# A two-layer graph attention kernel: z's first group and the second wqk in later steps of the first stage, output stores behind the transpositions in the last stages

### What does this kernel compute?

```python
mask = rel_edges == 0                       # (8, 1024, 1024)
for k in range(2):
    q = jnp.einsum('bnd,fd->bnf', x, Wq[k]) + bq[k]      # 128 features
    kk = jnp.einsum('bnd,fd->bnf', x, Wk[k]) + bk[k]
    scores = jnp.einsum('bof,bif->boi', q, kk) / SCALE
    scores = jnp.where(mask, -10000000000.0, scores)
    attn = jax.nn.softmax(scores, axis=2)
    attn = jnp.where(mask, 0.0, attn)
    ctx = jnp.einsum('boi,bid->bod', attn, x)
    ctx = jnp.einsum('bnd,ed->bne', ctx, Wc[k])
    x = layer_norm(x + ctx, ln_g[k], ln_b[k])
```

### What was edited?

In the first stage, the group `("z", 0, 0)` moves from step 0 to the front of step 1, and `("wqk", 1, 0)` from step 1 to step 2, between q's second group and wc's. The list has as many groups as before. For the last pair alone, SyncE issues a step's output store behind the step's transpositions instead of ahead of them; the other pairs store in `transfers`, which is as it was.

```diff
-    FIRST_SCHEDULE = [[("reach", 0, 0), ("z", 0, 0)],
-                      [("z", 1, 0), ("z", 2, 0), ("wqk", 1, 0), ("z", 3, 0), ("peak", 1, 0)],
-                      [("q", 1, 0), ("wc", 1, 0)], [("xT", 0, 1), ("xT", 1, 1)], [("xT", 2, 1), ("xT", 3, 1)],
+    FIRST_SCHEDULE = [[("reach", 0, 0)],
+                      [("z", 0, 0), ("z", 1, 0), ("z", 2, 0), ("z", 3, 0), ("peak", 1, 0)],
+                      [("q", 1, 0), ("wqk", 1, 0), ("wc", 1, 0)], [("xT", 0, 1), ("xT", 1, 1)], [("xT", 2, 1), ("xT", 3, 1)],
                       [("z", 0, 1), ("z", 1, 1)], [("q", 0, 1)], [("k", 0, 1), ("k", 1, 1)]]
...
             def step(p, last, g):
                 s, t = g // TILES, g % TILES
+                for j, of in halved_in(last, g):
+                    turn_x(p, last, of, j)
+                if exists(p, last, g - 1) and not (last and g - 1 == LATE):
+                    transpose(p, g - 1)
                 for side, j in stores_in(g) if last else []:
...
                     sp.dma_start(out_v[p * 2 + side, j],
                                  nodes[made][:, 2 * j:2 * j + 2, :]).then_inc(stored[made][j], 16)
-                for j, of in halved_in(last, g):
-                    turn_x(p, last, of, j)
-                if exists(p, last, g - 1) and not (last and g - 1 == LATE):
-                    transpose(p, g - 1)
                 if not last:
                     transfers(p, g)
```

### What did one profiled run look like?

The page is one execution under the profiler, slowest core; times in us unless marked ns, Lnnn a source line. Parts: engine busy times, 40 slices in busy tenths (PEclk is TensorE's granted clock), DMA queues, the critical chain, the costliest instruction groups (busy, mean ns, idle before and its releaser), DMA issues.

```text
span 695.3 us, 14755 instructions
## 1 busy us (share of the span) xinstructions
PE 684.4 (98%) x5101; PEld 502.3 (72%) x5101; DVE 626.6 (90%) x1295; ACT 512.9 (74%) x840; POOL 489.8 (70%) x809
## 2 busy tenths in 40 slices
PE   8899999999999999999999999999999999999996
PEld 6577767777776777767777776777767777776765
DVE  6899989999998998999999998899989989888897
ACT  6877897767777788776777778877686777777661
POOL 4997766677667676677667667667767667667686
PEclk9999999999999999999999999999999999999999
DMA  9886899899999999789999798898999985586474
GB/s 334 293 190 157 180 238 193 183 181 208 220 200 216 194 189 241 159 198 214 209 219 215 185 196 211 190 208 182 210 213 177 249 176 121 116 147 127 108 151 122
DMA packets 351298, 134.15 MB, mean 193 GB/s; under 512 B 325492, under 2 KB 342904, under 8 KB 351224
## 3 DMA queue, kind: packets, MB, share of 16 engines
q1 hardware_dynamic: 350768, 132.41, 86.5%
q0 software_dynamic: 160, 0.52, 0.2%
q10 hardware_dynamic: 296, 0.26, 0.1%
HBM read 43.52 MB, written 8.39 MB: 75 GB/s over the span
## 4 chain that ended last, share of the span: by engine, by line
PE 95%; DVE 2%; issue 1%; DMA 1%; ACT 1%; POOL 0%; POOLq 0%; DVEq 0%; ACTq 0%
PE proj_ps L1121 23%; PE ctx_ps L1256 16%; PE ctx_ps L1257 16%; PE ctx_ps L1258 16%; PE scores_ps L1227 8%; PE scores_ps L1221 8%; PE scores_ps L1222 8%; PE ctx_ps L1121 1%; DMA landing<-halves 1%; DVE halves L1003 1%; PE scores_ps L1273 0%; PE proj_ps L1162 0%; DVE masked_scores L994 0%; ACT probs_ps L767 0%; DVE y L1030 0%
## 5 line engine op out<-in xcount | busy, mean ns | idle before, releaser
L1256 PE MATMUL ctx_ps<-z,landing 128*128 128x256 f16 x1024 | 279.1, 273 | 1.0 <-DVE y L1030 0.6
L1257 PE MATMUL ctx_ps<-z,landing 128*128 128x256 f16 x1024 | 279.1, 273 | 0.0
L1258 PE MATMUL ctx_ps<-z,landing 128*128 128x256 f16 x1024 | 279.1, 273 | 0.0
L994 DVE CUSTOM_DVE_ANT_0 masked_scores<-scores_ps,penalty 128x1024 f32<-128x1024 f32 x128 | 156.0, 1218 | 30.3 <-PE scores_ps L1227 28.8
L767 ACT ACTIVATE probs_ps<-masked_scores,exp_bias,minus_scale 128x1024 f32<-128x1024 f32 x124 | 149.8, 1208 | 4.2
L1003 DVE SCALAR_TENSOR_TENSOR halves<-probs_ps,halves 128x1024 f16<-128x1024 f32 x124 | 151.1, 1219 | 0.0
L646 POOL TENSOR_TENSOR var_eps<-moments,eps 128x1 f32<-128x1 f32 x124 | 28.1, 227 | 150.1 <-DVE moments L1052 150.1
L787 ACT ACTIVATE halves<-probs_ps 128x1024 f16<-128x1024 f32 x124 | 125.7, 1014 | 2.2
L1256 PEld LDWEIGHTS ctx_ps<-z,landing 128*128 128x128 f16 x1024 | 100.2, 98 | 19.7 <-DVE y L1030 0.9
L1257 PEld LDWEIGHTS ctx_ps<-z,landing 128*128 128x128 f16 x1024 | 100.2, 98 | 18.0
L1258 PEld LDWEIGHTS ctx_ps<-z,landing 128*128 128x128 f16 x1024 | 100.2, 98 | 11.6
(11 more groups left out here) (150 smaller groups left out, 1047.8 us busy)
## 6 DMA issues: line engine op xcount, KB each, us to landing
adj_in<-in_adj SPq DMA_DIRECT2D x56, 512.0 KB, 4.7
nodes<-in_x SPq DMA_DIRECT2D x32, 256.0 KB, 3.5
out<-nodes SPq DMA_DIRECT2D x31, 256.0 KB, 2.9
nodes<-in_adj SPq DMA_DIRECT2D x8, 512.0 KB, 6.8
landing<-halves SPq DMA_TRANSPOSE x127, 3.8
xT<-x_halves SPq DMA_TRANSPOSE x56, 3.9
landing<-in_L_gnn_Wc SPq DMA_DIRECT2D x2, 256.0 KB, 5.0
gain<-in_L_gnn_ln_g POOLq DMA_DIRECT2D x1, 256.0 KB, 6.4
```

Source lines behind the costliest of these rows:

```text
L994: nc.vector.tensor_tensor_reduce(out=masked_scores[:, :], in0=scores_ps[:, :], in1=penalty[s % 2][:, t, :], scale=-1.0 / SCALE, scalar=3e3 ...
L1256: nc.tensor.matmul(ps, high, zz[:, i, 0, :], start=i == 0, stop=False)
L1257: nc.tensor.matmul(ps, high, zz[:, i, 1, :], start=False, stop=False)
L1258: done = nc.tensor.matmul(ps, low, zz[:, i, 0, :], start=False, stop=i == TILES - 1)
```

### How fast was the old version?

| | |
|---|---|
| time, median of 3 runs | 697.3 us (697.24, 697.3, 1469.97) |
| the profiled execution: its own time | 697.29 us |
| the profiled execution: its span | 695.3 us |
| TensorE busy (PE) | 684.4 us, 98% |
| VectorE busy (DVE) | 626.6 us, 90% |
| ScalarE busy (ACT) | 512.9 us, 74% |
| GpSimd busy (POOL) | 489.8 us, 70% |
| TensorE on the chain that ended last | 95% |
| granted TensorE clock, mean | 0.998 of full speed |

### Faster or slower?

New time over old: 1.0016, so close to no change.

The changed kernel takes 698.17 us (median of 20 runs, 697.66 to 700.01), the kernel before 697.25 us (median of 20). The ratio is 1.0016 with a 95% interval of 1.0009 to 1.0023: 1.1 us slower (0.6 to 1.6). The ratio and this difference go by means (698.42 against 697.29 us); the medians lie 0.9 us apart. One of the 20 executions of before, 1469.97 us, stands in its median alone and in neither the mean nor the ratio.

What follows compares the result with a forecast made beforehand. TensorE was taken to bound the kernel (684.4 of 695.3 us busy), so only its idle time counts. The sum was 697.3 + 1.0 - 0.4 = 697.9 us, with 8 in 10 between 696.6 and 698.9.

Steps and rivals of the forecast that it cites:

- the first term: First stage: chunk transposes of the fourth step start about 1.0 us later, and TensorE, running without a gap, never regains it.
- the second term: Last stage: with stores behind the transpositions, TensorE's wait for one stretched transposition should go, -0.4 us.
- The earlier second scores: First stage, second step: without z's group ahead, scores start when the first mask pass ends, 0.6 us earlier.
- 0.3 at the softmax: Second step: the last z group, and the softmax behind it, move by -0.6 + 1.31 - 0.44 = +0.3 us.
- 0.7 at the chunk transposes: Third step: wqk's split puts 0.74 us more on VectorE ahead of the fourth step's chunk transposes, counted as 0.7.
- The step that failed: Last stage: a store in flight probably stretched one transposition to 5.3 us; moving stores saves TensorE's 0.4 us wait.
- a possible exception: Last stage: the stores' new overlap falls where the landing has slack, except for the last transposition; no size given.
- The other side: Earlier second scores and first transposition pull the start forward 0.6 us, wqk's split hides in VectorE's idle time: 696.3 us.

Runs made afterwards that it cites:

- the long execution: Profiled execution of the kernel with only the first stage's new order, SyncE's stores as before: 699.63 us, the longest of its eleven; that kernel's median is 697.94 us.

### Why was the prediction right?

The forecast was 697.9 us, a loss of 0.6 us made of +1.0 in the first stage and -0.4 in the last; measured were 698.17 us and a loss of 1.1 us (0.6 to 1.6) by the means, 0.9 by the medians. The direction and the first term held; the second term did not, and the range (696.6 to 698.9) was wide enough to hold its error.

**The main cause is z's first group in the second step's list.** Of its 1.31 us, 0.72 filled a wait of TensorE for the first mask pass; moved away, it leaves that wait open. With that move alone the kernel took 697.92 us against 697.23 (ratio 1.0014, interval 1.0005 to 1.0022), and in its trace the sixth step's scores start 0.71 us later after the first step's than before; with the whole change 0.94 us later. With only the first stage's new order it took 697.94 us (ratio 1.0012), with only the stores' new place 697.09 (ratio 0.9999).

**The earlier second scores bought nothing.** Without z's group ahead of them they start 0.59 us earlier (0.6 was forecast). The row minimum of the second step is then ready 0.94 us earlier, at 23.72 us in the trace after. But ScalarE's softmax of that step stands behind all z groups of the list, and begins at 27.92. What sets it is TensorE's end of the last z group, and that moved by -0.59 + 1.31 = +0.72 us with z alone. In front of the second scores the 1.31 us group went and the start moved up by only 0.59 us: the other 0.72 us are now idle time of TensorE (the view, which draws out the matmuls' ends, shows 0.56), and nothing else fills them. The Trainium skill, TensorE: Matmul & The Clock Gate, section "Architectural detail: the array is 16× 32×32, not 1× 128×128", states that ScalarE and VectorE are strictly first in, first out; this case's traces agree, with 4.2 us from the row minimum's end (23.72) to the softmax that needs it (27.92).

**wqk's move gave back 0.44 us and took 0.66.** Its four transposes (0.44 us of TensorE) left the list ahead of the second step's softmax, which then starts 0.44 us earlier (measured alone). On TensorE they now stand where it waited 0.47 us ahead of the fourth scores, and that wait is gone. Its low half, 0.74 us on VectorE, came to stand ahead of the chunk transposes, whose wait grew from 0.26 to 0.92 us. Alone, the move makes +0.2 us in the trace, and no difference in the times (697.23 against 697.23 us). The forecast of +1.0 us for the stage was the sum of two terms: 0.3 at the softmax, from both moves together, and 0.7 at the chunk transposes; the trace after has 0.30 up to the third scores, 0.65 more up to the chunk transposes, and 0.94 at the sixth scores. In TensorE's idle time that is about +0.72 ahead of the second scores, -0.44 ahead of the fourth and +0.66 ahead of the chunk transposes. Nothing later gave it back: at the end of the kernel the shift is still 0.87 us.

**The step that failed: 0.4 us for the stores.** The forecast took one transposition's landing in 5.3 us, where the median is 3.7, for the work of an output store in flight, and expected TensorE's 0.4 us wait for it to be saved. Two things were wrong. First, the store was not the cause: with the stores behind the transpositions and no store moving data the same transposition still took 5.1 us, and in the traces of all six kernels a load of instructions falls into it. In the trace before, another transposition took 5.2 us with such a load and had landed before the last pair's first store was issued. The wait of TensorE was gone also in two kernels that kept the stores ahead, the first-stage order alone and wqk's move alone. Second, the wait was not worth its length: TensorE comes earlier to a later context product, and waits there longer for VectorE's y (1.0 us instead of 0.6 with the whole change; 0.82 instead of 0.58 with the stores alone). The two waits together were 0.96 us before, 0.97 with the whole change and 0.82 with the stores alone, so the saving was between nothing and 0.14 us. VectorE is at work for 6.6 of the 7 us from 668 to 675 us, and for 6.5 of the 7 after them, so to relieve it there is the next thing to try; no run did. The last transposition, which the forecast left as a possible exception, landed in 3.6 us before and after. With +1.0 and 0 in place of -0.4, the forecast would have been 698.3 us.

**The other side did not come.** The strongest way to a faster kernel was that the earlier second scores pull the start forward and wqk's split hides in VectorE's idle time, 696.3 us. The first fails because what follows waits for the last z group, which ends later; the second at the chunk transposes, which wait for that very low half.

What stays open: 0.94 us in the traces agrees with 0.9 us between the medians and with 1.1 us between the means (0.6 to 1.6), which a few long executions draw up; the times are no sharper than that. Whether the third mask pass hangs on the softmax or on the x scale that VectorE derives behind the last z group was not separated: in the trace after, the softmax ends at 29.58 us, the scale at 29.63, and the mask pass starts at 29.70. Both begin with the same z pass of ScalarE, so the last z group sets the start either way; what the softmax's place behind it costs by itself is not shown.

### What carries over to other kernels?

An engine that works in order starts a step's urgent work only when the last of the groups listed ahead of it has been fed, so read where the urgent item stands in each engine's list before moving work: advancing an input of it gains nothing while the list ahead of it grows. Work that fills a forced wait is free for as long as the wait lasts (here 0.72 of the group's 1.31 us), and moved away it opens that wait again. And a wait near the end is worth only the distance to the next wait behind it; before putting a slow transfer down to a neighbour, look at whether it is as slow without the neighbour.

### What was not expected of the hardware?

- From 630 us on, a 16-bit transposition of a tile by DMA lands in 3.6 to 4.0 us, and in 4.9 to 5.4 us where one load of instructions (0.02 MB) falls into its middle. That was so in six of six traces, for the same two transpositions (issued near 633 and 669 us, 2 us later in the long execution), with DMA rates of a few GB/s for the last packets; a third, with a load of 0.01 MB inside it and one of 0.02 MB only at its end, took 4.1 to 4.2. Over the whole trace before, the 36 of 127 that have such a load in their time have a median of 5.3 us and the 73 without any load of instructions one of 3.7, but some of these 73 reach 6.3, so the load is not the only thing that stretches a landing.
- VectorE's product of two one-column operands took 0.15 us in five traces and 1.68 us in the sixth, at the same place, while GpSimd was in a mask pass that reads SBUF (16.60 to 23.85 us for two of them; in the other traces the same overlap cost nothing). That execution was 699.63 us, 1.7 us above its kernel's median. The Trainium skill, SBUF — State Buffer, section "SBUF: two separate sides", states that VectorE operations with two SBUF inputs and GpSimd operations that read SBUF share a port pair that one holds for its whole instruction. The five traces in which the product took 0.15 us in the middle of such a pass do not agree with that. In the sixth the overlap fits, but the stall ended at about 21.2 us and not with GpSimd's first mask pass at about 20.2, so the cause is not shown.
- Executions more than 1.3 us above their kernel's median came only where z's group had left the first step: 4 of 42 in those three kernels, none of 74 with the group in place (the 1469.97 us aside; the highest of the others is 1.0 us above). The 1.3 us were chosen after the fact, and four executions are few. The group may have covered part of such stalls, since 0.59 us of slack stood behind the first mask pass; this was not tried.
